# A perceiver layer in fp32: rounding work of batches 0 to 4 split in another order

## The diff under test

In step 0 ScalarE splits the context of batch 2 ahead of three weight sums instead of behind them; VectorE does that context's lo part and `v_last` ahead of the V evacuation, and moves the lo parts of the three K weight sums to step 1. In step 1 TensorE transposes x's second tile ahead of the last V product of batch 2 and VectorE takes `xt_lo` before the V evacuation. In step 2 ScalarE splits the first two context blocks of the pair of batches 4 and 5 ahead of two of its K evacuations. VectorE's `q_trig(1)` goes from the end of step 2 into step 3, behind the masks and two sums. In step 3 the output weight WO is split ahead of the first block of the next pair on both engines. No operation is added or removed and no wait is changed.

```diff
@@ -761,23 +761,24 @@
                     k_evac(b + 1, 1)
                     before_o_hi(b)
                     next_mask(b)
+                    if b == 2:
+                        for i in (O_T1, O_X1):
+                            part_hi(PAIR_FIRST, i)
                     k_evac(b + 1, 2)
                     for g in range(G):
                         pt_evac(b, g)
                     k_evac(b + 1, 3)
                     if b == 0:
                         ln_apply(1, x[:, 1, :])
+                        plain_ctx_hi(2)
                         for i in (F_S1, F_S2, F_S3):
                             w_sum_hi(WK, i)
-                        plain_ctx_hi(2)
                     if b == 1:
                         xt_hi(1)
                         for i in (F_S1, F_S2, F_S3, F_S4):
                             w_sum_hi(WV, i)
                     if b == 2:
                         q = PAIR_FIRST
-                        for i in (O_T1, O_X1):
-                            part_hi(q, i)
                         w_sum_hi(WK, F_S4)
                         for i in (O_22, O_T32):
                             part_hi(q, i)
@@ -836,12 +837,12 @@
                     if j == 3:
                         qt_evac(t + 1)
                     next_mask(b)
+                    if b == PAIR_FIRST * 2 - 1:
+                        w_hi(WO)
                     if q <= PAIR_LAST:
                         part_hi(q, O_T1)
                     v_copy(p, 5)
                     k_copy(p, 1, 4)
-                    if b == PAIR_FIRST * 2 - 1:
-                        w_hi(WO)
                     if last:
                         act.wait_ge(s_qmm, TILES)
                         w_hi(AQ)
@@ -1111,16 +1112,17 @@
                     if b == 2:
                         part_lo(PAIR_FIRST, O_T1)
                         part_lo(PAIR_FIRST, O_X1)
+                    if b == 1:
+                        for i in (F_S1, F_S2, F_S3):
+                            w_sum_lo(WK, i)
                     k_cos_plain(b + 1, 1)
                     if b == 0:
-                        for i in (F_S1, F_S2, F_S3):
-                            w_sum_lo(WK, i)
-                    plain_v_evac(b + 1, 1)
-                    if b == 0:
+                        plain_ctx_lo(2)
                         v_last()
-                        plain_ctx_lo(2)
                     if b == 1:
                         xt_lo(1)
+                    plain_v_evac(b + 1, 1)
+                    if b == 1:
                         for i in (F_S1, F_S2, F_S3, F_S4):
                             w_sum_lo(WV, i)
                     if b == 2:
@@ -1130,7 +1132,6 @@
                         q_bias(1)
                         k_sum(PAIR_FIRST, 0, S_11)
                         part_lo(PAIR_FIRST, O_T4)
-                        q_trig(1)
 
                 def even_step(b, t, j):
                     p, q = b // 2, b // 2 + 1
@@ -1176,6 +1177,8 @@
                     k_sum(p, 0, S_12)
                     k_sum(p, 0, S_22)
                     if j == 3:
+                        if t == 0:
+                            q_trig(1)
                         q_rotate(t + 1)
                     inverse_sums(b)
                     pair_parts(b)
@@ -1187,11 +1190,11 @@
                     if j == 1:
                         xt_lo(t + 1)
                     k_sum(p, 1, S_22)
+                    if b == PLAIN - 1:
+                        w_lo(WO)
                     if q <= PAIR_LAST:
                         part_lo(q, O_T1)
                     k_cos(b + 1, 2)
-                    if b == PLAIN - 1:
-                        w_lo(WO)
                     if last:
                         w_lo(AQ)
 
@@ -1517,13 +1520,13 @@
                     plain_k_product(b + 1, 2)
                     probs_transposed(b)
                     plain_k_product(b + 1, 3)
-                    if b == 0:
+                    if b <= 1:
                         extra_step(b, t, j)
                     plain_v_product(b + 1, 1, 0)
                     plain_v_product(b + 1, 1, 1)
                     if b == PLAIN - 2:
                         k_product(PAIR_FIRST, 0, 2)
-                    if b > 0:
+                    if b > 1:
                         extra_step(b, t, j)
                     if b == PLAIN - 2:
                         k_product(PAIR_FIRST, 0, 5)
```

## What the kernel has to compute

```
x:   (32, 32, 512)     context: (32, 257, 512)     16 heads of 32, all fp32
x = x + cross(layernorm(x), context)       # below
x = x + causal_self_attention(layernorm(x))
x = x + moe(layernorm(x))                  # 8 experts 512x512, top 2 of 8

def cross(x, context):
    q = x @ Wq + bq
    k, v = split(context @ Wkv + bkv)      # per batch 257 x 512 each
    q, k = rotate(q), rotate(k)            # te*cos - to*sin, te*sin + to*cos
    attn = softmax(where(mask, q @ k.T * 64 ** -0.5, -inf))
    return (attn @ v) @ Wo + bo
```

## Where the time went without the edit

| | value |
|---|---|
| median of three runs | 777.29 us |
| the profiled execution's own time / its span | 776.16 / 774.3 us |
| TensorE (PE) busy | 739.7 us, 96% |
| VectorE (DVE) busy | 560.2 us, 72% |
| ScalarE (ACT) busy | 408.4 us, 53% |
| GpSimd (POOL) busy | 345.6 us, 45% |
| PE busy in 33 to 50 us / 50 to 70 us | 15.96 of 17 / 19.51 of 20 us |
| PE busy in 70 to 75 / 75 to 80 / 80 to 85 / 85 to 90 us | 5.00 / 4.29 / 4.82 / 4.59 us |
| PE busy in 100 to 105 / 105 to 110 / 110 to 140 us | 4.97 / 3.93 / 30.00 us |
| granted PE clock in all of these stretches | 1.00 |
| ACT, hi part of the output weight (line 603), starts 98.38 us | 1.92 us |
| DVE, k_cos of batch 4, last part (line 954), starts 98.59 us | 0.43 us |
| DVE, first mask of batch 4 (line 983), starts 103.98 us | 0.42 us |
| DVE, q_trig(1) (lines 918 and 919), starts 84.07 us | 0.68 + 0.68 us |

### Its profile

How to read it: one execution, slowest core, us unless ns; L and a number is a source line. 1 busy time by engine, 2 the same in 40 slices (tenths; PEclk the granted TensorE clock), 3 DMA queues, 4 the chain that set the end, 5 groups by cost and what they waited for, 6 DMA issues and landing times. The chain is left out here.

```text
span 774.3 us, 23209 instructions
## 1 busy us (share of the span) xinstructions
PE 739.7 (96%) x9494; PEld 646.1 (83%) x9495; DVE 560.2 (72%) x1293; ACT 408.4 (53%) x930; POOL 345.6 (45%) x364
## 2 busy tenths in 40 slices
PE   8999999999999999999999999997899999599997
PEld 7888889999899989988989989985677777478884
DVE  6786786967868768778697696755888998812236
ACT  5445466565566556555656556553566665133330
POOL 1664455456456545655545545521132221246640
PEclk9999999999999999999999999999999999789999
DMA  8310301121101011010120110133943238634538
GB/s 287 142 35 23 118 2 58 64 69 58 38 28 56 9 57 58 9 56 6 54 64 2 57 64 2 57 110 109 366 195 136 96 124 321 219 124 172 183 130 325
DMA packets 23317, 78.99 MB, mean 102 GB/s; under 512 B 3344, under 2 KB 4752, under 8 KB 20144
## 3 DMA queue, kind: packets, MB, share of 16 engines
q1 hardware_dynamic: 19536, 65.50, 23.6%
q0 software_dynamic: 3680, 12.06, 4.7%
HBM read 58.93 MB, written 18.61 MB: 100 GB/s over the span
## 5 line engine op out<-in xcount | busy, mean ns | idle before, releaser
L1356 PE MATMUL bank<-ctx_parts_hi,wparts 128*128 128x258 f32 x224 | 67.2, 300 | 0.7 <-DVE ctx_parts_lo L890 0.7
L890 DVE TENSOR_TENSOR ctx_parts_lo<-craw,ctx_parts_hi 128x1032 fp32r<-128x1032 f32 (+1 forms) x56 | 63.2, 1129 | 2.7 <-ACT ctx_parts_hi L626 2.6
L1357 PE MATMUL bank<-ctx_parts_hi,wparts 128*128 128x258 f32 x224 | 63.3, 283 | 0.0
L1358 PE MATMUL bank<-ctx_parts_lo,wparts 128*128 128x258 f32 x224 | 63.3, 282 | 0.0
L1383 PE MATMUL bank<-wparts,ctx_parts_hi 128*128 128x256 f32 x224 | 63.1, 282 | 0.0
L1381 PE MATMUL bank<-wparts,ctx_parts_hi 128*128 128x256 f32 x224 | 62.9, 281 | 0.0
L1384 PE MATMUL bank<-wparts,ctx_parts_lo 128*128 128x256 f32 x224 | 62.9, 281 | 0.0
L657 ACT ACTIVATE v<-bank 128x512 f32<-128x512 f32 x56 | 33.2, 594 | 52.8 <-PE bank L1384 52.3
L475 POOL TENSOR_TENSOR ksin<-kb_even,const 128x258 f32<-128x258 f32 (+1 forms) x42 | 46.7, 1112 | 31.5 <-ACT kb_even L647 30.2
L661 ACT ACTIVATE wraw<-wraw,nmax 128x257 f32<-128x257 f32 x96 | 47.9, 501 | 22.8 <-DVE nmax L983 21.0
L1356 PE MATMUL bank<-ctx_parts_hi,w_sums_hi 128*128 128x258 f32 x168 | 52.0, 309 | 0.6 <-DVE wraw L962 0.4
(11 more groups left out here) (413 smaller groups left out, 2623.6 us busy)
## 6 DMA issues: line engine op xcount, KB each, us to landing
craw<-ctx_t_dram SPq DMA_DIRECT2D x32, 516.0 KB, 4.3
expert_lo<-weights_dram SPq DMA_DIRECT2D x8, 1024.0 KB, 12.2
expert_hi_scratch<-wraw SPq DMA_DIRECT2D x16, 512.0 KB, 2.6
wparts<-expert_hi_scratch SPq DMA_DIRECT2D x8, 1024.0 KB, 8.9
wraw<-weights_dram SPq DMA_DIRECT2D x6, 1024.0 KB, 4.9
expert_lo<-ffn_out_scratch SPq DMA_DIRECT2D x16, 256.0 KB, 5.5
x<-x_dram SPq DMA_DIRECT2D x8, 256.0 KB, 4.4
craw<-weights_dram SPq DMA_DIRECT2D x2, 1024.0 KB, 5.0
```

The lines of the kernel that those rows point to most:

```text
L890: dve.tensor_tensor(dst[1], src, dst[0].bitcast(F32), ALU.subtract).then_inc(s_clo, 1)
L1356: pe.matmul(psum, whi_i[:, i, cols], hi[:, i, :], start=own and i == 0, stop=False, skip_group_check=not own)
L1357: pe.matmul(psum, wlo_i[:, i, cols], hi[:, i, :], start=False, stop=False, skip_group_check=not own)
L1358: last = pe.matmul(psum, whi_i[:, i, cols], lo[:, i, :], start=False, stop=i == 1, skip_group_check=not own)
```

## Forecast, written ahead of the run

TensorE was taken to bound the kernel; closing six of its waits gives 3.8 us, less 0.4 us for new waits, so 777.3 - 3.4 = 773.9 us, range 772.9 to 776.1 us.

## Measured

Run time stayed within half a per cent, down by 0.38%.

The changed kernel takes 774.26 us (median of 20 runs, 772.0 to 777.39); the kernel before took 776.57 us beside it (median of 20, 775.51 to 782.4). These medians lie 2.3 us apart. The ratio estimated from all the runs is 0.9962, with a 95% interval from 0.9949 to 0.9974, which makes the gain about 3.0 us, and between 2.0 and 4.0 us. Both kernels spread over more than 5 us from run to run, which is more than the difference between them.

What follows compares the result with a forecast made beforehand.

Steps and rivals of the forecast that it cites:

- TensorE sets the pace, so only its gaps count: Whole kernel: TensorE is busy 739.7 of 774.3 us; only its gaps between 33 and 110 us count.
- Each piece closes the wait it is aimed at: Batches 0 to 4: each moved piece of work removes one TensorE wait, of 0.4 to 1.1 us.
- six rows of waiting: TensorE's waits where the change acts: 0.4, 0.7, 0.5, 0.7, 0.4 and 1.1 us, the largest in batch 4.
- The sum of 3.8 us from the rows of waiting: Batches 0 to 4: closing TensorE's waits saves 0.4 + 0.7 + 0.5 + 0.7 + 0.4 + 1.1 = 3.8 us.
- 0.4 us for small new waits: Allowance of 0.4 us kept back from the 3.8 us, for small waits the new order might create.
- the way to the other side: Late WO data or hi part holds up batch 4's scores and V copies by 1.92 + 2.29 us: about 778.8 us.
- the margin of 0.3 us: Batch 4's last k_cos would end near 100.2 us, only some 0.3 us before its scores are due.
- Nearly all of the gain reaches the end: After the change TensorE stays bound, so nearly all of the 3.8 us was expected at the kernel's end.
- the clock as 1.00 in batches 0 to 4: TensorE's granted clock was taken as 1.00 throughout batches 0 to 4.

## Afterwards

### Why the prediction was right, and where its steps missed

**The main cause.** The kernel went from 776.57 to 774.26 us (ratio 0.9962, 0.9949 to 0.9974; about 3.0 us) because TensorE, which is busy 96% of the span, lost seven short waits in batches 0 to 4 of the cross-attention. A step is the time from the first score product of one batch to that of the next. The five steps 0 to 4 took 90.57 us before and 86.43 us after, 4.14 us less, and the steps behind them to batch 21 were the same to 0.1 us. With the output weight's split alone put back, steps 1 to 4 still saved 3.0 us; with it alone moved in the old kernel, step 4 alone became shorter by its piece, by 1.35 us. The lengths of steps 2 to 4 came back to within 0.1 us in every kernel that had the same pieces. Only the output weight's piece was run apart from the others: that each of the other pieces closed its own wait is read from which wait went and what had ended it, and not shown piece by piece.

**Forecast of 773.9 us.** The measured 774.26 us lies within the range of 772.9 to 776.1 us, and faster by over 0.2% was given a chance of 0.83. The forecast gain of 3.4 us stands against about 3.0 us measured (2.0 to 4.0 us). The closeness is in part luck: closing the waits was worth 4.6 to 4.8 us and not 3.8 us, the new wait cost 0.5 to 0.7 us and not 0.4 us, the part behind the cross-attention, taken as unchanged, took 1.5 us more in the profiled pair, and the kernel before, counted at 777.3 us, measured 776.57 us beside the changed one.

**TensorE sets the pace, so only its gaps count.** Right. Nothing else in these steps changed the length of a step: VectorE's busy time fell by 0.6 us in the whole launch and is of no account.

**Each piece closes the wait it is aimed at.** Right for all of them: every one of the six rows of waiting (1.1, 0.7, 0.7, 0.5, 0.4 and 0.4 us) is gone, and so is one of 0.2 us for a K copy. For the output weight a run shows it by itself: with its split alone moved, the wait of 1.1 us for the V copy was gone and the other waits stayed, but for one of 0.7 us, whose absence has another cause, told at the end. For the others only the list of waits of the whole change shows it.

**The sum of 3.8 us from the rows of waiting.** Too small. A row counts idle time between the modelled end of one matmul and the start of the next, and matmuls overlap: two that follow each other start 0.12 us apart while each is shown as 0.28 us long. This is the largest wait in the kernel before (start, duration, operation, idle before):

```profile
104.58 0.28 PE L1383 MATMUL bank<-wparts,ctx_parts_hi 128*128 128x256 f32 x1
104.69 0.28 PE L1384 MATMUL bank<-wparts,ctx_parts_lo 128*128 128x256 f32 x1
106.07 0.39 PE L1381 MATMUL bank<-w_sums_hi,ctx_parts_hi 128*128 128x256 f32 x1 [1.09 <-ACT v L657]
```

It reads 1.09 us, yet its two matmuls start 1.38 us apart, and the step with it became 1.30 to 1.35 us shorter in the four kernels that split the output weight early. The closed waits, 3.9 us by the rows, were worth 4.6 to 4.8 us: the 4.14 us saved, and the 0.46 to 0.67 us that a new wait took.

**"0.4 us for small new waits", and the way to the other side.** The way to a slower kernel was that VectorE now has the output weight's lo part and a context block in front of batch 4's last k_cos, which would end 0.3 us before its scores are due. It half came true: the wait came, the slower kernel did not. The k_cos ended at 97.65 us, and TensorE waited 0.53 us for it by the profile. Step 3 took 16.87 us; it took 16.20 us with the output weight put back, and 16.41 us with k_cos done ahead of the block, and neither has the wait; so the wait cost 0.46 to 0.67 us (why these two differ by 0.2 us is open). The step of the prediction that missed is the margin of 0.3 us: it was counted against the scores' old place, 16.8 us behind the start of the step, though the same prediction closed a wait of 0.4 us ahead of them, and they were now due after 16.2 us. The k_cos ended 16.8 us behind the start of the step, only 0.2 us later than forecast. With the output weight's split alone moved it ended as late, 16.7 us, and cost nothing, since the scores were still due at 16.8 us. The durations were off as well, since they were of an idle neighbour: the block took 1.24 us instead of 0.70 and the k_cos 0.96 instead of 0.43, as GpSimd's two products of the same time took 4.04 us together, instead of 0.74 and 0.99. All these are elementwise operations with two operands in SBUF, and an operation that began while the other engine was in one got longer, while the one begun first did not: the output weight's lo part began 0.02 us ahead of GpSimd's product and kept its 2.29 us, and with the output weight's split put back a k_cos that began 0.05 us ahead of one kept its 0.43 us, while GpSimd's took 0.99 us. The Trainium skill, on the page "SBUF — State Buffer", section "Who interferes with whom", has it that VectorE with two SBUF inputs and GpSimd reading SBUF contend for a shared pair of ports, which is an exclusive lock. The traces here agree, with those durations.

**Nearly all of the gain reaches the end.** Right for the 400 us behind the change: the lead over the kernel before was 3.9 to 4.0 us until batch 21 and 4.5 us at the last batch, where the last 0.6 us came from two steps that vary by as much in any kernel. Missed for the end: the prediction took the clock as 1.00 in batches 0 to 4 and did not reckon with the later stretches in which it is granted at the low level. In the profiled pair the changed kernel had one more such stretch ahead of the self-attention and lost 1.5 us there; the spans differ by 2.8 us. With extra matmuls that keep TensorE busy in the two waits of 1.7 and 3.3 us there, the clock stayed at 1.00 in them, the way from the last scores to the self-attention took 18.7 us instead of 20.1 and 21.7 us, and the two kernels took 776.89 and 772.03 us, 4.9 us apart. The times alone are too wide for a proof that the whole 4.1 us arrives: the interval of that difference reaches from about 3 to 7 us, that of the plain pair from 2 to 4 us.

The clock of each run narrows it down. Within one kernel a run whose mean granted clock over the launch is lower by 0.001 took about 0.55 us longer, in 20 runs of the changed kernel (clocks of 0.979 to 0.986) as in 30 of the kernel before that were timed beside the later kernels (0.977 to 0.986). At 0.982, for one, the kernel before averaged 777.9 us in seven runs and the changed kernel 774.2 us in four. A straight line through all 50 puts the two 3.9 us apart at equal clock, with a 95% interval from 3.5 to 4.4 us; this is an estimate, as the two sets were not timed together. In the same way the kernel with the output weight put back comes out 3.5 us below the kernel before (its steps 1 to 4 and the changed kernel's step 0 save about 3.4 us), the one with the output weight alone 1.6 us (1.35 us by its step 4), and the pair with the extra matmuls 4.1 us apart, each give or take 0.6 to 0.9 us. So the lead of batches 0 to 4 does reach the end, and what hides part of it is the clock of single runs. The mean clock is 0.9818 over the 20 runs and 0.9824 over the 30, a difference worth 0.3 us and within their scatter, so nothing shows that the low stretches hit the changed kernel more often. In three other kernels without extra matmuls, two of them with most of the change, the same wait of 1.7 us was not followed by a low stretch, which speaks for chance.

### What to carry to other kernels

Where one engine is busy 96% of the time, list its waits in the stretch to be changed, with their releasers, and ask of each whether the releaser's engine had an earlier hole for that work: seven waits of 0.2 to 1.1 us were worth 0.4% here without any work removed. Price them from start to start rather than by the idle time shown, and price moved VectorE work by what it takes while GpSimd runs, not by its quiet duration. Count a margin against the place that the other closed waits leave, not against the old one. When single runs spread over 5 us and the change is worth 4 us, the lengths of single steps in the trace decide: here 26 of the 31 came back to within 0.1 us where the clock and the code were the same. Times of single runs are best compared at the same mean granted clock.

### What the runs showed of the hardware that was not expected

The granted clock fell without any idle time of TensorE. In four of the seven profiled executions (one each of the kernel before, the changed one and five variants) TensorE was busy for 10.00 of 10 us at a clock of 1.00 from 30 to 40 us and was then granted 0.51 to 0.73 from 40 to 45 us; step 0 took 19.99 to 21.59 us there, against 18.47 us. The last idle time before it was about 1 us between 22.7 and 24.7 us, which all seven have. What TensorE did just before the drop was narrow: 32 matmuls of 64 or 32 columns, 0.11 us apart, from about 37.3 to 40.8 us (0.8 us later in two of the executions), where the matmuls of 256 columns around them stand 0.12 us apart. So the busy share of 10.00 of 10 us hides a stretch with few columns. In the kernel with the output weight put back the drop came at its end, seen in the longer matmuls:

```profile
40.29 0.28 PE L1461 MATMUL quad<-othi,wparts 128*128 128x64 f32 x1
40.41 0.34 PE L1463 MATMUL quad<-othi,wparts 128*128 128x32 f32 x1
40.59 0.40 PE L1461 MATMUL quad<-othi,wparts 128*128 128x64 f32 x1
```

The Trainium skill, on the page "TensorE: Matmul & The Clock Gate", section "Part 1: The HAM clock gate (the "warmup" mystery)", has the clock halved when the engine has been idle. That agrees with the drops around the waits of 1.7 and 3.3 us ahead of the self-attention; the one of 1.7 us was followed by a drop in one kernel and not in the four others that have it. The drop near 40 us had 16 to 18 us without a gap before it, so idle time does not account for it. All seven executions have the narrow matmuls and three of them kept the clock, so those alone do not decide it either; that they are the cause is not shown.

A step can also change because the two engines meet differently. In the kernel with only the output weight moved, step 1 took 15.83 instead of 16.60 us although nothing of it was changed. Step 0 had run at the low clock, and so GpSimd's sum (45.68 to 46.97 us) was over before VectorE began the context's lo part at 47.35 us, which then took 1.22 us; in the kernel before the two overlapped, it took 2.24 us, and TensorE waited 0.7 us for it. What a low stretch costs can therefore be less than its matmuls' extra time where a wait follows.
